# Banded attention behind a group norm: the last 32 token tiles of the statistics are turned on TensorE and summed from PSUM, the constants load behind them, and the first pair's scores are lowered row by row

## The chip, the cores and the metric

The program runs on the 8 cores of one Trainium2 chip. Every core does the same work on other rows, and no core waits for another one inside the program. The time of an execution is that of its slowest core in microseconds of device time, the median over the runs. In a core, TensorE (PE in the profile) multiplies matrices into PSUM, VectorE (DVE), ScalarE (ACT) and GpSimd (POOL) work on the elements, and SyncE (SP) only issues DMA transfers. Each engine runs its own list of instructions in order, and semaphores tie the lists together.

## The reference

`x` is 2 images of 128 x 256 tokens with 256 channels. The output is `x` plus an attention layer that is fed with the group-normed `x`:

```python
def _gn(v, G=32, eps=1e-5):
    g = v.reshape(B_, H_, W_, G, C_ // G)
    m = jnp.mean(g, axis=(1, 2, 4), keepdims=True)
    s = jnp.var(g, axis=(1, 2, 4), keepdims=True)
    return ((g - m) / jnp.sqrt(s + eps)).reshape(v.shape)
...
qkv = x2 @ w_in.T + b_in                    # x2: rows of 256 tokens, 256 channels
scores = jnp.einsum('bhid,bhjd->bhij', q, k) / jnp.sqrt(D)      # 4 heads of 64
scores = jnp.where(abs(i - j) <= 16, scores, -jnp.inf)
out = softmax(scores) @ v
y = out @ w_out.T + b_out
...
x = x + attention(_gn(x), w_in, b_in, w_out, b_out)
```

The mean and the variance of a group of 8 channels run over a whole image, so no row can be projected before the statistics of the image are known.

## The kernel before

**The two stages.** A core owns 32 of the 128 rows of its image. It reads its own rows and the 96 others for the statistics (33.5 MB), and only then projects, weighs and writes its own 32 rows, in 16 pairs of rows (512 tokens a pair). The second stage is one loop on each engine over the pairs `t`: TensorE does `project_v(t)`, `project_out(t - 2)`, `scores(t)`, `weigh_pair(t - 1)`, `project_q(t + 1)`, `project_k(t + 1)`. There the order is written out by hand and the engines wait for one another by counting semaphores.

**The statistics.** Tokens lie on the partitions. A unit is 32 token tiles of 128 tokens (4 MB), or 16 at the end. There are 2 own units and 5 others of 32 tiles, one of 16 tiles, and one of 16 tiles that is cut into two pieces by channels (`PIECES`, half of the channels each). They land in `stat_ring`, 3 slots of 4 MB; SyncE waits in `load_stat` until a slot is free. DVE takes the statistics of most groups with `bn_stats` (`take_stats`, L828), one instruction for a group of 8 channels over all tiles of a piece. ACT sums the rest (`HELP`: 8, 6 or 3 groups), each group with a sum and a sum of squares (`sum_stats`, L621). POOL makes deviations from a base mean and their squares (`deviations`), and TensorE adds all of it over the partitions into `ps_sums` (`meet_stats`). The own rows are also turned by TensorE (`turn_own`, L366), and ACT keeps them with channels on the partitions in `x_raw`.

**From the statistics to the first product.** `finish` (DVE) makes the last piece's deviations and squares, waits for `stats_met`, picks each channel's group with the 0/1 matrix `mine` (`sum_parts`, L850), adds up (L854), makes mean, variance and `rough` (the reciprocal of the root), and scales the weights of q into `w_hi` (L867). `project_first` then starts on TensorE. `keep_warm` issues products of `wo_hi` that nobody reads.

**The first pair.** After q's first projection ACT keeps the first half of q and DVE the second half (`keep_q_first`). After `scores(0)` DVE adds the mask to both rows at once (`mask_scores`, L916), finds the smallest value per query (`find_peaks`, L941; scores are negated), subtracts it row by row (`lower_scores`, L922). ACT exponentiates (`exponent`), and DVE divides (`divide_exps`, L980 to L984) and turns the result (L991). In the pair's shadow POOL makes the low parts of the next pairs' inputs (`x_low`, L781 and L785) and adds the output bias to the residual rows (`residual`, L772).

```python
            PIECES = [(u, range(KH)) for u in range(len(UNITS) - 1)]
            PIECES += [(len(UNITS) - 1, range(k, k + 1)) for k in range(KH)]
```

Of the kernel before, what the change touches and what calls it, by code (L numbers as in the profile page):

```python
# [27 lines left out]
HELP = {(32, 2): 8, (16, 2): 6, (16, 1): 3}  # L28

WARM_END, WARM_BEFORE = 8, (6, 0, 0)  # L30
# [3 lines left out]
def constants(seq, channels):  # L34
# [12 lines left out]
    return mask.reshape(P, -1), unit, mine  # L47


def banded_attention(nc, x_own, x_rest, w_in_t, w_out_t, b_in_c, b_out_r, mask_d, unit_d, mine_d, out):  # L50
# [21 lines left out]
    rest_units = (REST * SEQ // P - sum(TAIL)) // WHOLE  # L72
    UNITS = [WHOLE] * (own_units + rest_units) + list(TAIL)
    assert sum(UNITS) * P == (OWN + REST) * SEQ and own_units <= SLOTS and len(TAIL) <= SLOTS
    COUNT = sum(UNITS) * P * GS

    PIECES = [(u, range(KH)) for u in range(len(UNITS) - 1)]
    PIECES += [(len(UNITS) - 1, range(k, k + 1)) for k in range(KH)]
    OWN_PIECES, WHOLES = own_units, len(UNITS) - 1
# [7 lines left out]
    def source(piece):  # L87

        u, tiles = PIECES[piece]
        cols = slice(P * tiles.start, P * tiles.stop)  # L90
# [6 lines left out]
        if len(tiles) == KH:  # L97
            return tokens.rearrange("(p j) c -> p (j c)", p=P)
        return tokens.rearrange("(p j) c -> p j c", p=P)[:, :, cols]

    with ExitStack() as ctx:  # L101
# [9 lines left out]
        unit = sb("unit", [P, P])  # L111
# [27 lines left out]
        mine = sb("mine", [P, HG])  # L139
# [18 lines left out]
        def slot(piece):  # L158
            u, tiles = PIECES[piece]
            size = UNITS[u] * P * len(tiles)  # L160
            start = 0
            if piece >= WHOLES:

                start = (piece - WHOLES) % 2 * (WHOLE * C // 2)
                piece = WHOLES + (piece - WHOLES) // 2
            return stat_ring[:, piece % SLOTS, start:start + size].rearrange("p (j c) -> p j c", j=UNITS[u])

        def landing(piece):

            u, tiles = PIECES[piece]  # L170
            if u < own_units:
                return slot(piece).rearrange("p (n j) c -> p n (j c)", j=TT)
            if len(tiles) == KH:
                return slot(piece).rearrange("p j c -> p (j c)")
            return slot(piece)
# [84 lines left out]

        FIRST, LATE = 3, 2
        W_PARTS = [slice(0, C), slice(C, 2 * C), slice(2 * C, W3)]
        CONSTS = 3 + len(shares)

        block = ctx.enter_context(nc.Block())

# [811 lines left out]
```

## Time and profile before

| | us |
|---|---|
| median of 3 runs (380.21 to 381.10) | 380.98 |
| the profiled execution, its whole time | 379.96 |
| its span, from the first to the last instruction of the slowest core (core 5) | 378.4 |
| spans of the 8 cores | 377.5 to 378.4 |
| last instruction of the statistics on DVE, on core 5 | 113.4 |

All rows below are of core 5, and times count from the first instruction of its span. A row of the timeline has the start, the duration, the engine, the line of the kernel, the operation, what it writes and reads, the shapes, and how many instructions of that kind are merged in the row; in square brackets stands how long the engine had been idle and what ended that. A TensorE row counts passes: an f32 product other than a transpose has two.

### The profile page before, as it was taken

The page shows a single profiled execution, that of the slowest core. Times are in us where ns is not written, and L with a number is a line of the kernel's source. Part 1 is how long each engine was busy: PE and PEld are TensorE (multiplying, and loading weights), DVE is VectorE, ACT ScalarE, POOL GpSimd, SP SyncE. Part 2 cuts the span into 40 slices and gives each one's busy share as a digit, 9 for nine tenths or more (in the row PEclk, how much of TensorE's full clock was granted, in tenths as well). Part 3 has the DMA queues.
Part 4 walks back from the last instruction along what each step waited for, and adds up shares of the span by engine and source line. Part 5 has one row for each costly group of instructions (what it writes and reads, how often), then busy time and mean ns, then how long its engine had stood idle before and what let it go on. Part 6 is the DMA issues. An engine that isn't in the chain of part 4 may idle for free.

```text
span 378.4 us, 10788 instructions; the slowest of 8 cores (377.5 to 378.4 us)
## 1 busy us (share of the span) xinstructions
PE 293.0 (77%) x4259; PEld 248.6 (66%) x4259; DVE 273.9 (72%) x522; ACT 205.6 (54%) x442; POOL 140.0 (37%) x104
## 2 busy tenths in 40 slices
PE   0076631111068989999999999999999999999985
PEld 0064431111056768988889888898887988979884
DVE  0095858565997599887686776867768777698784
ACT  0089999655996556264363643636526355262450
POOL 1000010000013998728447274472744827420002
PEclk9999985555559999999999999999999999999999
DMA  7999999999980310304133041330412404124014
GB/s 188 317 342 359 340 340 336 336 347 322 280 234 11 105 56 3 94 20 113 38 79 108 6 113 38 79 103 12 113 48 66 111 8 113 53 63 112 5 37 133
DMA packets 25298, 52.80 MB, mean 140 GB/s; under 512 B 1056, under 2 KB 22048, under 8 KB 24480
## 3 DMA queue, kind: packets, MB, share of 16 engines
q1 hardware_dynamic: 25248, 52.12, 44.8%
q8 instruction: 34, 0.56, 0.6%
q14 instruction: 16, 0.13, 0.1%
HBM read 43.72 MB, written 8.39 MB: 138 GB/s over the span
## 4 chain that ended last, share of the span: by engine, by line
PE 63%; DMA 12%; issue 9%; DVE 9%; ACT 6%; POOLq 1%; SPq 0%; DVEq 0%; ACTq 0%
PE ring L349 43%; PE ps_y L349 10%; PE ps_o L349 8%; DMA stat_ring<-in_x_rest 7%; DVE lane_stat L828 5%; DMA mine<-in_mine 5%; ACT ring L621 2%; ACT x_raw L605 2%; PE ring L366 1%; ACT q_apart L657 1%; DVE score L922 1%; DVE x_raw L969 1%; POOLq L101 1%; ACT prob L669 0%; DVE prob L984 0%
## 5 line engine op out<-in xcount | busy, mean ns | idle before, releaser
L349 PE MATMUL ring<-xT,w_hi 128*128 128x512 f32 x384 | 122.9, 403 | 3.1 <-ACT q_apart L657 2.2
L828 DVE BATCH_NORM_STATS2 lane_stat<-stat_ring 128x6 f32<-128x256 f32 (+1 forms) x236 | 70.8, 378 | 41.3 <-DMA stat_ring<-in_x_own 22.3
L349 PEld LDWEIGHTS ring<-xT,w_hi 128*128 128x128 f32 x384 | 69.6, 188 | 24.9 <-issue 9.3
L349 PE MATMUL ring<-xT,w_lo 128*128 128x512 f32 x192 | 74.9, 396 | 0.0
L785 POOL TENSOR_TENSOR xT<-x_centred,xT 128x1024 fp32r<-128x1024 f32 x15 | 36.0, 2397 | 80.3 <-ACT xT L631 79.9
L686 ACT ACTIVATE oT<-ps_o 128x1024 fp32r<-128x1024 f32 x15 | 15.4, 1028 | 81.5 <-PE ps_o L349 80.2
L781 POOL TENSOR_SCALAR x_centred<-x_raw,neg_mean 128x512 f32<-128x512 f32 x30 | 54.9, 1840 | 6.0 <-DVE xT L890 6.0
L621 ACT ACTIVATE ring<-stat_ring,minus_first 128x256 f32<-128x256 f32 (+1 forms) x104 | 45.1, 434 | 12.1 <-DMA stat_ring<-in_x_rest 11.8
L772 POOL TENSOR_TENSOR x_raw<-x_raw,b_out 128x1024 f32<-128x1024 f32 x16 | 38.3, 2393 | 36.0 <-DVE probT L991 31.9
L349 PE MATMUL ps_y<-wo_hi,oT 128*128 128x256 f32 x256 | 49.1, 283 | 1.0 <-DVE x_raw L969 1.0
L657 ACT ACTIVATE q_apart<-ring,bq 64x512 f32<-64x512 f32 x62 | 42.3, 682 | 4.1 <-PE ring L349 3.4
L366 PE MATMUL ring<-unit,stat_ring 128*128 128x128 f32 x128 | 20.9, 300 | 27.4 <-DMA mine<-in_mine 20.1
L349 PEld LDWEIGHTS ps_y<-wo_hi,oT 128*128 128x128 f32 x256 | 40.7, 189 | 2.0 <-issue 1.2
L349 PEld LDWEIGHTS ring<-xT,w_lo 128*128 128x128 f32 x192 | 36.1, 188 | 8.4
L795 POOL TENSOR_TENSOR lane_moved<-lane_stat,first_mean 128x48 f32<-128x48 f32 (+3 forms) x9 | 2.6, 288 | 103.3 <-DVE lane_stat L828 53.8
L349 PE MATMUL ps_o<-lane_sum,share_one 128*128 128x16 f32 (+2 forms) x16 | 4.3, 346 | 46.8 <-ACT ring L621 46.8
L366 PEld LDWEIGHTS ring<-unit,stat_ring 128*128 128x128 f32 x128 | 15.5, 154 | 32.5 <-issue 32.5
L349 PE MATMUL ps_y<-wo_lo,oT 128*128 128x256 f32 x128 | 36.2, 283 | 0.0
L631 ACT ACTIVATE xT<-x_raw,neg_mean 128x512 fp32r<-128x512 f32 x32 | 21.4, 714 | 26.9 <-PE ring L349 26.9
L349 PEld LDWEIGHTS ps_o<-lane_sum,share_one 128*128 128x128 f32 x16 | 3.9, 299 | 48.0 <-issue 48.0
L349 PE MATMUL ring<-k_sb,q_apart 128*64 128x64 f32 x1024 | 33.4, 224 | 0.0
L349 PEld LDWEIGHTS ring<-k_sb,q_apart 128*64 128x64 f32 x1024 | 31.2, 138 | 2.9 <-issue 1.1
(79 smaller groups left out, 441.0 us busy)
## 6 DMA issues: line engine op xcount, KB each, us to landing
stat_ring<-in_x_rest SPq DMA_DIRECT2D x5, 4096.0 KB, 24.3
stat_ring<-in_x_own SPq DMA_DIRECT2D x2, 4096.0 KB, 23.1
x_raw<-in_x_own SPq DMA_DIRECT2D x16, 512.0 KB, 6.1
out<-x_raw SPq DMA_DIRECT2D x15, 512.0 KB
stat_ring<-in_x_rest SPq DMA_DIRECT2D x1, 2048.0 KB, 22.6
stat_ring<-in_x_rest SPq DMA_DIRECT2D x2, 1024.0 KB, 15.9
w_in<-in_w_in_t SPq DMA_DIRECT2D x1, 768.0 KB, 11.2
mask<-in_mask SPq DMA_DIRECT2D x1, 512.0 KB, 7.8
```

The lines of the kernel that those rows point to most:

```text
L101: with ExitStack() as ctx:
L349: return pe.matmul(o, l, r, start=start, stop=stop)
L366: last = pe.transpose(ring[:, done % (2 * KH), P * j:P * (j + 1)], slot(piece)[:, TT * pair + j, P * k:P * (k + 1)], unit[:])
L605: act.activation(x_raw[:, n // KH, n % KH].rearrange("c (p j) -> c j p", j=TT), ring[:, n % (2 * KH)].rearrange("c (j p) -> c j p", j=TT), ...
L621: act.activation(ring[:, done % (2 * KH), 0:UNITS[u] * GS].rearrange("p (j c) -> p j c", c=GS), slot(piece)[:, :, first:first + GS], funct ...
L631: last = act.activation(xT[:, t % 2, 0, k, HALO:HALO + RING], x_raw[:, t, k], ACT.Identity, bias=neg_mean[:, k:k + 1])
L657: last = act.activation(q_apart[lanes, m, :, e], ring[lanes, QV.start + m].rearrange("p (a b) -> p a b", b=QB), ACT.Identity, bias=bq[lane ...
L686: act.activation(oT[:, 0], ps_o[:], ACT.Identity).then_inc(ohi_made, 1)
L772: pool.tensor_tensor(residual_of(t), residual_of(t), b_out[:].unsqueeze(1).broadcast_to([P, TT, C]), ALU.add).then_inc(res_made, 1)
L781: last = pool.tensor_scalar(x_centred[:, k], x_raw[:, t, k], neg_mean[:, k:k + 1], None, ALU.add)
L785: pool.tensor_tensor(xT[:, h, 1, :, tokens], x_centred[:], xT[:, h, 0, :, tokens].bitcast(F32), ALU.subtract).then_inc(xlo_made, 1)
L828: last = dve.bn_stats(lane_stat[:, u, g].rearrange("p e s -> p (e s)"), slot(piece)[:, :, first:first + GS])
```

## The change

**Statistics.** The pieces by channels are gone. The units are now 2 own and 4 other ones of 32 tiles and two of 16 tiles (which share a slot), and the last 32 tiles come as 8 quads of 4 token tiles (512 KB each). TensorE turns each quad into two halves of 128 channels x 512 tokens in PSUM (`turn_quad`, 4 transposes a half, banks `half % 4`), and `bn_stats` takes 512 tokens of one channel from PSUM in one instruction (`take_half`); three of the 16 halves go to ACT (`sum_turned_half`). POOL and DVE make deviations and squares of these, and TensorE adds them over the channels of a group with `same_group` (`meet_turned`, `meet_rest`). What came by lanes is reduced earlier (`reduce_lanes`, after half 9), so `finish` needs one reduction in place of a product and a reduction.

**Clock.** 48 products of 128 columns stand ahead of unit 6 on TensorE and 16 of 256 columns ahead of the first quad, and 4 in place of 8 of 512 columns behind the statistics.

**Constants.** `unit` and `mine` are one transfer; `w_out`, `b_out` and `b_in` are issued behind the last quad, `w_in` is cut into two. So `bq`, `wo_hi`, `wo_lo` and the addition into `b_out` move behind the statistics too.

**First pair.** ACT keeps half of the lanes of each part of q and DVE the other half; mask, peak and subtraction go row by row (`lower_by_rows`); ACT exponentiates a row ahead of keeping the next part of q; `project_v(1)` waits for each part of q alone, and `project_k(1)` waits for the second row's mask.

```diff
-HELP = {(32, 2): 8, (16, 2): 6, (16, 1): 3}
-WARM_END, WARM_BEFORE = 8, (6, 0, 0)
+QUADS = 8
+BY_ACT = (1, 3, 5)
+LATE_QUADS = 2
+HELP = {32: 8, 16: 6}
+WARM_END, WARM_EARLY, WARM_BEFORE = 4, 48, 16
...
             load_stat(0)
-            for dst, src in ((unit, unit_d), (b_in, b_in_c), (mine, mine_d)):
-                sp.dma_start(dst[:], src).then_inc(first_in, 16)
-            for piece in range(1, SLOTS):
-                load_stat(piece)
-            for dst, src in ((b_out[:], b_out_r), (w_out[:], w_out_t.rearrange("(k p) n -> p k n", p=P))):
-                sp.dma_start(dst, src).then_inc(late_in, 16)
...
+            sp.dma_start(unit_mine[:], unit_mine_d).then_inc(first_in, 16)
+            for u in range(1, len(UNITS)):
+                load_stat(u)
+            wait_for_slot(QUAD_SLOT - SLOTS)
+            for q in range(QUADS):
+                sp.dma_start(quad(q), quad_source(q)).then_inc(quad_in[q], 16)
...
+            def turn_quad(q):
+
+                pe.wait_ge(quad_in[q], 16)
+                for k in range(KH):
+                    half = KH * q + k
+                    before = half - 2 * KH
+                    if before >= 0 and is_act(*HALVES[before]):
+
+                        pe.wait_ge(turned_summed, 2 * (BY_ACT.index(before // KH) + 1))
+                    elif before >= 0:
+
+                        pe.wait_ge(turned_taken, taken_before(before) + 1)
+                    for j in range(TT):
+                        first = C * j + P * k
+                        last = pe.transpose(half_bank(half)[:, P * j:P * (j + 1)], quad(q)[:, first:first + P], unit)
+                    last.then_inc(half_turned, 1)
...
+            for u in range(len(UNITS) - 1):
+                if u == len(UNITS) - 2:
+                    pe.wait_ge(warm_made, 1)
+                    keep_warm(WARM_EARLY, width=P)
+                meet_stats(u)
+            keep_warm(WARM_BEFORE, width=C)
+            pe.wait_ge(groups_set, 2)
+            for q in range(QUADS):
+                turn_quad(q)
+                if q == QUADS // 2 - 1:
+                    meet_stats(len(UNITS) - 1)
+            meet_turned(slice(0, QUADS - LATE_QUADS))
+            meet_rest()
+            meet_turned(slice(QUADS - LATE_QUADS, QUADS))
+            carry_bias()
             keep_warm(WARM_END)
...
+            def take_half(half):
+
+                q, k = HALVES[half]
+                dve.wait_ge(half_turned, half + 1)
+                dve.bn_stats(lane_turned[:, k, q].rearrange("p e s -> p (e s)"), half_bank(half)
+                             ).then_inc(turned_taken, 1)
...
+            def lower_by_rows(t):
+                dve.wait_ge(s_done, t + 1)
+                dve.wait_ge(mask_in, 16)
+                for s in range(TOGETHER):
+                    blocks = slice(HB * s, HB * (s + 1))
+                    dve.tensor_tensor(score[:, blocks],
+                                      ring[:, KS.start + s].rearrange("p (a b) -> p a b", b=KB),
+                                      mask[:].rearrange("p (a b) -> p a b", b=KB)[:, blocks], ALU.add
+                                      ).then_inc(first_masked[s], 1)
+                    dve.wait_ge(first_masked[s], 1)
+                    dve.tensor_reduce(peak[:, blocks], score[:, blocks], AX_X, ALU.min).then_inc(first_peak, 1)
+                    dve.wait_ge(first_peak, s + 1)
+                    lower_scores(t, s)
...
+            for half, (q, k) in enumerate(HALVES):
+                if not is_act(q, k):
+                    take_half(half)
+                if half == KH * (QUADS // 2 + 1) - 1:
+                    reduce_lanes()
             finish()
...
+                if tiles[0] == 0 and t == 1:
+                    pe.wait_ge(first_masked[1], 1)
```

Three places show how this moves instructions. The first is DVE from the landing of the fifth unit of the other rows to `finish`. Before, it stood like this (`stat_in0` is the semaphore of a landing in slot 0, `half_in` that of a piece by channels):

```order
L828 BN_STATS lane_stat<-stat_ring 128x6 [waits stat_in0]
L828 BN_STATS lane_stat<-stat_ring 128x6 x23
L828 BN_STATS lane_stat<-stat_ring 128x6 [waits stat_in1]
L828 BN_STATS lane_stat<-stat_ring 128x6 x25
L828 BN_STATS lane_stat<-stat_ring 128x6 [waits half_in0]
L828 BN_STATS lane_stat<-stat_ring 128x6 x12
L828 BN_STATS lane_stat<-stat_ring 128x6 [waits half_in1]
L828 BN_STATS lane_stat<-stat_ring 128x6 x12
L842 TENSOR_TENSOR lane_moved<-lane_stat,first_mean 128x26 [waits stat_taken]
L846 TENSOR_TENSOR lane_moved<-lane_moved 128x26 [waits last_dev]
L850 TENSOR_TENSOR sum_parts<-ps_o,mine 128x128 [waits base_kept,stats_met]
L854 TENSOR_REDUCE sums<-sum_parts 128x4 [waits fin_dve]
```

The same place of DVE after the change (`small_in` are the two units of 16 tiles, `half_turned` a half that TensorE has turned):

```order
L971 BN_STATS lane_stat<-stat_ring 128x6 [waits small_in0]
L971 BN_STATS lane_stat<-stat_ring 128x6 x25
L971 BN_STATS lane_stat<-stat_ring 128x6 [waits small_in1]
L971 BN_STATS lane_stat<-stat_ring 128x6 x25
L979 BN_STATS lane_turned<-ring 128x6 [waits half_turned] x8
L985 TENSOR_TENSOR sum_parts<-ps_o,unit_mine 128x128 [waits lanes_met]
L990 TENSOR_REDUCE sums_lanes<-sum_parts 128x4 [waits lanes_parted]
L979 BN_STATS lane_turned<-ring 128x6 [waits half_turned] x5
L1002 TENSOR_TENSOR moved_turned<-lane_turned,base 128x2x4 [waits turned_taken]
L1006 TENSOR_TENSOR moved_turned<-moved_turned 128x2x4 [waits last_dev]
L1009 TENSOR_REDUCE sums<-ps_o 128x4 [waits stats_met]
```

The wait for a whole unit of 4 MB became a wait for 2 MB, and 13 instructions on turned halves took the place of the last 26 on tokens.

The second place is TensorE around the end of the statistics. Before:

```order
L349 MATMUL ps_y<-wo_hi 128x512 x5
L349 MATMUL ps_o<-lane_stat,share_one 128x52 [waits stat_taken]
L349 MATMUL ps_o<-lane_moved,share 128x2x52 [waits squares_made]
L349 MATMUL ps_o<-lane_sum,share_one 128x2x3 [waits lane_summed]
L349 MATMUL ps_o<-lane_stat,share_one 128x26 [waits wo_high_made,stat_taken]
L349 MATMUL ps_o<-lane_moved,share 128x2x26 [waits last_dev]
L349 MATMUL ps_y<-wo_hi 128x512 x8
L349 MATMUL ring<-xT,w_hi 128x512 [waits x_kept,first_half_high,w_high_made0]
```

After the change, the last half's transposes and what follows them (`late_in` is the landing of `w_out` and `b_in`):

```order
L461 MATMUL ring<-unit_mine,stat_ring 128x128 [waits turned_summed]
L461 MATMUL ring<-unit_mine,stat_ring 128x128 x3
L400 MATMUL ps_o<-lane_turned,same_group 128x2x12 [waits turned_taken]
L400 MATMUL ps_o<-moved_turned,same_group_share 128x4x12 [waits turned_squared]
L400 MATMUL ps_o<-sum_turned,same_group 128x2x3 [waits turned_summed]
L400 MATMUL ps_o<-sums_lanes,unit_mine 128x4 [waits lanes_reduced]
L400 MATMUL ps_o<-lane_turned,same_group 128x2x4 [waits turned_taken]
L400 MATMUL ps_o<-moved_turned,same_group_share 128x4x4 [waits last_dev]
L400 MATMUL ps_y<-w_out,b_in 128x256 [waits late_in]
L400 MATMUL ps_y<-w_out,b_in 128x256
L400 MATMUL ps_y<-wo_hi 128x512 x4
L400 MATMUL ring<-xT,w_hi 128x512 [waits first_half_high,w_high_made0]
```

The product for the bias came in between the statistics and the first projection, with a wait for a transfer.

The third place is DVE in the first pair. Before:

```order
L905 TENSOR_SCALAR q_apart<-ring,bq 64x16x32 [waits apart_cleared,bq_made,q_done]
L905 TENSOR_SCALAR q_apart<-ring,bq 64x16x32
L951 STREAM_TRANSPOSE v_sb<-ring 128x2x16x32 [waits v_done]
L916 TENSOR_TENSOR score<-ring,mask 128x1024 [waits s_done,mask_in]
L941 TENSOR_REDUCE peak<-score 128x16 [waits s_masked]
L922 TENSOR_TENSOR score<-score,peak 128x512 [waits peak_found]
L922 TENSOR_TENSOR score<-score,peak 128x512
L980 TENSOR_REDUCE total<-prob 128x8 [waits exp_done]
```

After the change:

```order
L1060 TENSOR_SCALAR q_apart<-ring,bq 64x16x32 [waits apart_cleared,bq_made,q_done]
L1060 TENSOR_SCALAR q_apart<-ring,bq 64x16x32 [waits q_done]
L1185 TENSOR_TENSOR b_out<-ps_y,b_out 128x256 [waits bias_carried,b_out_in]
L1187 TENSOR_TENSOR wo_lo<-w_out,wo_hi 128x512 [waits wo_high_made]
L1115 STREAM_TRANSPOSE v_sb<-ring 128x2x16x32 [waits v_done]
L1074 TENSOR_TENSOR score<-ring,mask 128x512 [waits s_done,mask_in]
L1079 TENSOR_REDUCE peak<-score 128x8 [waits first_masked0]
L1086 TENSOR_TENSOR score<-score,peak 128x512 [waits first_peak]
L1074 TENSOR_TENSOR score<-ring,mask 128x512
L1079 TENSOR_REDUCE peak<-score 128x8 [waits first_masked1]
L1086 TENSOR_TENSOR score<-score,peak 128x512 [waits first_peak]
```

The additions into `b_out` and `wo_lo` came in ahead of turning v, and the second row's mask stands behind the first row's subtraction.

## Rows read from the trace of the kernel before

**Rows 1.** Chain that ended last: start us, us, what.
```profile
67.82 27.56 DMA stat_ring<-in_x_rest
95.47 5.79 DVE lane_stat L828 x18
...
117.19 1.23 PE ring L349 x4
...
135.52 0.69 ACT q_apart L657
```

**Rows 2.** Timeline of DVE, 82 to 114 us.
```profile
82.61 7.93 DVE L828 BATCH_NORM_STATS2 lane_stat<-stat_ring 128x6 f32<-128x256 f32 x24 [3.15 <-DMA stat_ring<-in_x_rest]
95.47 17.96 DVE L828 BATCH_NORM_STATS2 lane_stat<-stat_ring 128x6 f32<-128x256 f32 x76 [4.93 <-DMA stat_ring<-in_x_rest]
...
108.34 5.09 DVE L828 BATCH_NORM_STATS2 lane_stat<-stat_ring 128x6 f32<-128x128 f32 x26
```

**Rows 3.** Stretches: busy us (and count) of PE, PEld, DVE, ACT, POOL; PEclk, DMA share, GB/s.
```profile
82.00:94.00 12.00, 1.57 (x6) 1.36 (x6) 7.93 (x24) 7.96 (x32) 0.55 (x2) 0.50 0.97 325
...
104.00:106.00 2.00, 1.19 (x5) 0.94 (x5) 2.00 (x11) 2.00 (x12) 0.24 (x1) 0.50 0.83 197
```

**Rows 4.** DMA issues: KB each, median us to landing; and SyncE's timeline.
```profile
w_in<-in_w_in_t SPq DMA_DIRECT2D x1, 768.0 KB, 11.2
...
101.10 4.58 SPq L319 DMA_DIRECT2D w_in<-in_w_in_t  x1
```

**Rows 5.** Stretches of PE: busy us (count), PEclk, DMA share, GB/s.
```profile
28.00:48.00 20.00, 13.54 (x88) 1.00 1.03 345
54.00:56.00 2.00, 0.00 (x0) 0.71 0.89 311
112.00:113.00 1.00, 1.00 (x7) 0.56 0.39 160
```

**Rows 6.** Timeline of PE, the own rows' transposes.
```profile
20.07 4.24 PE L366 MATMUL ring<-unit,stat_ring 128*128 128x128 f32 x19 [20.07 <-DMA mine<-in_mine]
...
25.52 0.63 PE L366 MATMUL ring<-unit,stat_ring 128*128 128x128 f32 x4 [0.23 <-ACT x_raw L605]
```

**Rows 7.** Timeline of DVE, end of the statistics.
```profile
113.54 0.19 DVE L842 TENSOR_TENSOR lane_moved<-lane_stat,first_mean 128x26 f32<-128x26 f32 x1
...
114.67 0.29 DVE L850 TENSOR_TENSOR sum_parts<-ps_o,mine 128x128 f32<-128x128 f32 x1 [0.65 <-PE ps_o L349]
115.06 0.28 DVE L854 TENSOR_REDUCE sums<-sum_parts 128x4 f32<-128x128 f32 x1
```

**Rows 8.** Timeline of DVE in the first pair.
```profile
129.12 1.23 DVE L916 TENSOR_TENSOR score<-ring,mask 128x1024 f32<-128x1024 f32 x1 [0.84 <-PE ring L349]
...
132.15 1.93 DVE L922 TENSOR_TENSOR score<-score,peak 128x512 f32<-128x512 f32 x1
...
136.00 1.48 DVE L984 TENSOR_TENSOR prob<-prob,total 128x512 f32<-128x512 f32 x1
```

**Rows 9.** L922 over the whole span: duration ns min/median/max, first and last start.
```profile
L922 DVE TENSOR_TENSOR score<-score,peak x30: 678/692/2042, 132.1 to 348.6; 128x512 f32<-128x512 f32 x30
```

**Rows 10.** Timeline of POOL in the first pair.
```profile
124.70 2.41 POOL L785 TENSOR_TENSOR xT<-x_centred,xT 128x1024 fp32r<-128x1024 f32 x1 [0.21 <-POOL x_centred L781]
...
131.12 2.41 POOL L785 TENSOR_TENSOR xT<-x_centred,xT 128x1024 fp32r<-128x1024 f32 x1 [0.21 <-POOL x_centred L781]
...
134.13 2.80 POOL L772 TENSOR_TENSOR x_raw<-x_raw,b_out 128x1024 f32<-128x1024 f32 x1
```

**Rows 11.** Timeline of PE, the first pair's weighing.
```profile
141.34 2.09 PE L349 MATMUL ps_o<-probT,v_sb 32*64 32x64 f32 x128
```

**Rows 12.** Timeline of ACT in the first pair.
```profile
124.36 0.68 ACT L647 ACTIVATE k_sb<-ring,b_in 128x512 f32<-128x512 f32 x1
```

**Rows 13.** Instructions of DVE by form: count, busy us, mean ns, idle before.
```profile
L932 DVE TENSOR_TENSOR score<-ring,mask 128x512 f32<-128x512 f32 x2 | 1.4, 686 | 0.8 <-PE ring L349 0.8
...
L1007 DVE TENSOR_TENSOR wo_lo<-w_out,wo_hi 128x512 fp32r<-128x512 f32 x1 | 0.7, 731 | 0.0
```

More of the change, by code:

```diff
@@ L85, in banded_attention, with source @@
     out_pairs = out.rearrange("(n r) (t p) c -> p n (r t) c", p=P, r=TOGETHER)
-    def source(piece):
-        u, tiles = PIECES[piece]
-        cols = slice(P * tiles.start, P * tiles.stop)
+    def source(u):
         if u < own_units:
@@ L156, in banded_attention, with place, slot, landing @@
             pass
[L158 to L170, printed above, removed]
-            if u < own_units:
[L172 to L175, printed above, removed]
+        def place(u):
+            return sum(UNITS[:u]) // WHOLE, sum(UNITS[:u]) % WHOLE
+        def slot(u):
+            n, start = place(u)
+            return stat_ring[:, n % SLOTS, C * start:C * (start + UNITS[u])].rearrange("p (j c) -> p j c", c=C)
+        def landing(u):
+            if u < own_units:
+                return slot(u).rearrange("p (n j) c -> p n (j c)", j=TT)
+            return slot(u).rearrange("p j c -> p (j c)")
+        QUAD_SLOT = sum(UNITS) // WHOLE
+        def quad(q):
+            return stat_ring[:, QUAD_SLOT % SLOTS, C * TT * q:C * TT * (q + 1)]
         xT = sb("xT", [P, 2, 2, KH, HALO + RING + LINE], F32R)
@@ L609, in sum_stats @@
             def sum_stats(piece):
-                u, tiles = PIECES[piece]
+                u = piece
                 _, helped = groups_of(piece)
@@ L654, in keep_q @@
                 act.wait_ge(q_done, KH * t + m + 1)
-                for e in range(2):
+                for e in range(2 if t >= 1 else 1):
                     lanes = slice(D * e, D * (e + 1))
@@ L723, in _ @@
             act.wait_ge(apart_cleared, 1)
-            for m in range(KH - 1):
+            act.wait_ge(bq_made, 1)
+            for m in range(KH):
                 keep_q(0, m)
@@ L727, in _ @@
                 keep_k(0, m)
+            act.activation(wo_hi[:], w_out[:], ACT.Identity).then_inc(wo_high_made, 1)
             for t in range(PAIRS):
@@ L826, in take_stats @@
                 for g in range(taken.start, taken.stop):
-                    first = GS * g - P * tiles.start
+                    first = GS * g
                     last = dve.bn_stats(lane_stat[:, u, g].rearrange("p e s -> p (e s)"),
@@ L1016, in _ @@
             keep_q_first()
+            dve.wait_ge(bias_carried, 1)
+            dve.wait_ge(b_out_in, 16)
+            dve.tensor_tensor(b_out[:], ps_bias, b_out[:], ALU.add).then_inc(bias_added, 1)
+            dve.wait_ge(wo_high_made, 1)
+            dve.tensor_tensor(wo_lo[:], w_out[:], wo_hi[:].bitcast(F32), ALU.subtract).then_inc(wo_split, 1)
             for t in range(PAIRS):
```

313 lines of the change are left out of this document (196 added, 117 removed).

## The prediction

> **What bounds the kernel now.** I read the chain of waits first. Up to 117.2 us it runs through the statistics: the landing of the other rows until 95.4, then DVE, and from 117.19 TensorE's products, which carry it nearly to the end [rows 1]. So what ends the statistics earlier moves the whole second stage, which TensorE fills. The first product of the projection, at 117.19, is called F below.
>
> The timeline of DVE says why F is there. DVE waits for each 4 MB unit, takes it in 7.93 us and waits again; from 95.47, when the last whole unit is there, it works without a gap for 17.96 us, to 113.43 [rows 2]. The transfers are not what ends last there: they move 325 GB/s up to 94, and fall to 197 at 104 to 106 while the two pieces by channels arrive [rows 3], but DVE is then behind them. From 113.43 to F there are 3.76 us of short steps [rows 1, 7].
>
> **The change: the load.** `w_out` and `b_out` (256 and 128 KB by their shapes) leave the place ahead of the other rows. 393 kB at 325 GB/s are 1.2 us [rows 3], so the unit taken from 82.61 starts at 81.4 and is done at 89.3. The next 4 MB come as two halves, 6.45 us each at that rate: they land at 87.7 and 94.2. The eight quads end 12.9 us later, at 107.1.
>
> **The change: DVE.** The first unit of 16 tiles is there when DVE comes at 89.3, where it stood idle before until 95.47. 26 instructions on 128 values take 5.09 us [rows 2], so the two units end at 94.4 and 99.5. Then 13 halves of 512 values: 24 of 256 take 7.93 and 26 of 128 take 5.09, that is 0.33 and 0.196 each, 0.134 per 128 more, which extends to 0.60; 13 are 7.8 us. No row has `bn_stats` on PSUM. Below, the extension; above, a 512-wide operation that reads PSUM, 0.69 [rows 13], with 0.1 for a wait on TensorE, 0.79 or 10.3 us in all. I take 0.60, since the mask's 512 values include a second operand. `reduce_lanes` is the old product and reduction, 0.39 each from start to start [rows 7], 0.8 together. TensorE puts unit 7's six passes between the fourth and the fifth quad; six passes were 1.57 us at the slow clock [rows 3], and DVE then has little ahead, so I count 0.5 of idle time. 99.5 + 7.8 + 0.8 + 0.5 = 108.6. From the other side, the last quad lands at 107.1, its two halves are turned in about 0.63 us each [rows 6], and its last half is taken in 0.6: 109.0.
>
> **The change: TensorE.** The 48 narrow products start when unit 5's sums are in, near 91.4 (89.3, POOL's 0.55 and TensorE's own 1.57 [rows 3]). Transposes as wide started 0.22 us apart at first (4.24 for 19) and four in 0.63 later [rows 6]: 48 are 6 to 10.6 us. With unit 6's passes and 16 more products the first quad is turned from about 100, or 104 if the slow spacing lasts for most of them. DVE is free at 99.5, so I add 0.5 to the 108.6: statistics end at 109.1, 4.3 earlier than 113.43. ACT's three halves run beside.
>
> Whether the transposes keep up hangs on the clock. Between 28 and 48 us TensorE did 88 transposes and nothing else, at a granted clock of 1.00 (2.4 GHz), and it fell to 0.50 (1.2 GHz) in 54 to 56, when it did nothing; it rose in 112 to 113, behind the products that nobody reads [rows 5]. So I let the quads run at 2.4 GHz: 1.3 us each, below the 1.6 of their transfer. The Trainium skill (TensorE: Matmul & The Clock Gate, Part 4: PE-mode transpose) says that the full clock does not engage for transposes, because they do not count as busy in the same way. This trace does not agree for 28 to 48 us [rows 5]; the rule is the fourth case below.
>
> **The change: from the last half to F.** `finish` has one reduction where it had a product and a reduction: 0.39 less [rows 7], 3.4 in place of 3.76, and F is 112.5. The products for the bias and four idle ones lie beside DVE's 2.1 us from the reduction (115.06) to F [rows 1, 7]. The constants follow the last quad: q's weights, 256 KB, by 108, `w_out` and `b_in` by 109, the rest of `w_in` by 110.5, at 325 GB/s. They are wanted at 112.0, 110.3 and 112.5, so the cover is 1.3 to 4 us. Had they landed as `w_in` did, 11.2 us after an issue at 101.1 [rows 4], q's weights would come at 112.3 and cost 0.3.
>
> **The change: the first pair.** TensorE's path gains. The chain shows ACT keeping the second part of q of pair 1 from 135.52 to 136.21, and TensorE waiting for it [rows 1]; now `project_v(1)` needs only the first part at once, which ACT has earlier. But `weigh_pair(0)`, at 141.34 [rows 11], needs DVE's divided rows, and DVE does not gain. POOL's two-operand instructions stand in its way: the subtraction L922 took 1.93 us while L785 ran from 131.12 to 133.53, against a median of 0.69, and L984 took 1.48, to 137.48, while L772 ran until 136.93 [rows 8, 9, 10]. Such an operation of DVE with both operands in SBUF waits for POOL. With POOL's times unchanged against F, L984 of row 0 ends at 137.5 again. And `wo_lo` (0.73 [rows 13]), also with both operands in SBUF, now comes behind `wo_hi`, which ACT makes after its last piece of k (124.36 and 0.68 [rows 12]), so near 125.8, inside L785's 124.70 to 127.11, so it ends near 127.7. Turning v then ends where the mask began before, 129.1, and row 0's subtraction comes at 129.1 + 0.69 + 0.1 + 0.69 + 0.1 = 130.7, up to 131.1 if the old gap ahead of the first peak stays (0.4 more). That is just ahead of L785 at 131.12. `project_k(1)` then waits about 0.6 us for the second row's mask, inside what TensorE gained. I count 0 for the pair; the bounds are 0.7 gained (that ACT step off the path and DVE undisturbed) and the second case's 1.9 lost.
>
> The Trainium skill (SBUF — State Buffer, SBUF: two separate sides) says that the pair of ports is held for a whole instruction by whichever of such a DVE operation and a GpSimd one starts first, and that the other fully blocks. L922's 1.93 us beside L785 agrees [rows 8, 10]; by the rule those 0.4 us decide the second case below.
>
> **Sum.** 4.3 + 0.4 + 0 = 4.7. On the profiled execution: 378.4 - 4.7 = 373.7 of span, and with the 1.6 around it (379.96 - 378.4) 375.3. The median of the runs is 1.0 above that execution, so 376.3 there.
>
> **The cases** (all against the median, 380.98):
> 1. As summed: 376.3, or 375 to 377.4 with half a microsecond at each of landing and DVE. Chance 0.5. Better than that 0.1: landing at 340 GB/s instead of 325 is 1.1 earlier, and an undisturbed first pair 0.7 more, 374.5.
> 2. The first pair collides. If row 0's subtraction starts after L785, it ends at 134.1 instead of 131.4; the second mask, `project_k(1)` at 135.0, and then row 1's subtraction behind L772 follow, and weighing starts near 143.2 instead of 141.3. Cost 1.9: 378.2. For it speaks the margin of 0.0 to 0.4 us, against it that DVE is first in every count above. Chance 0.2.
> 3. DVE's work on halves is dearer than extended, 0.79 each: 2.5 later, 378.8. That contains the case that the change only moves work from landing to DVE. Chance 0.12.
> 4. The clock is not held through the quads. Eight transposes at 0.22 are 1.8 us, eight quads with unit 7's passes 15.8; from 100 they end near 115.8 and the statistics near 116.4, 3.0 after 113.43. Less the 0.4 of `finish`, 2.6 lost: 383.6, slower than before. It decides where a transpose costs more than 0.16: below that the quads end before 111. For it speaks that TensorE stands at 0.50 for all of 82 to 94 [rows 3], against it rows 5. Chance 0.08; the Trainium skill's rule above would make it the likeliest.
>
> Faster by over 0.3% (1.1 us, about what a measurement of this kernel can tell from no change) are cases 1 to 3 except for mixtures of 2 and 3: 0.85. Within: 0.07. Slower: 0.08. The range leaves out half of the better outcomes, the mixtures and case 4: 374.0 to 379.2.
>
> **What would show it.** In the changed profile: DVE's unit of 16 tiles starts within 0.5 us of the end of unit 5, near 89.4; `bn_stats` on 512 values is 0.6 from start to start; TensorE's clock is 1.00 from before the first quad; the last half ends at 108.6 to 109.6 and F is at 112 to 113; L1086 of row 0 takes 0.7, not 2; weighing starts 24.2 after F, as before (141.34 - 117.19). The prediction is wrong if F lies elsewhere by over a microsecond, or if that distance is not 24.2.

## The result, and the profile after

The changed kernel takes 383.44 us (median of 6 runs, 382.47 to 385.12) against 380.99 for the kernel before beside it: a ratio of 1.0076, 95% interval 1.006 to 1.0092. It is slower by 2.4 us; 376.3 was forecast. In one of the six runs of e1 below (397.16 us; the other five have a median of 377.75) and in two of the eleven runs of the kernel before beside e1 to e4, cores of one die ran at a lower clock for long, and the ratios leave these runs out.

The profiled execution took 384.92 us. I read core 5 first, since all rows of before are of core 5. This is its chain of waits (start us, us, what), up to the quads; [rows 1] answers to it.

```profile
58.56 22.79 DMA stat_ring<-in_x_rest
89.59 1.57 PE ps_o L400 x6
91.16 10.19 PE ps_y L400 x48
101.35 1.35 PE ps_o L400 x6
102.69 2.94 PE ps_y L400 x16
105.63 1.76 PE ring L461 x16
```

Before, this stretch of the chain belonged to DVE. Now it belongs to TensorE, and its longest piece is the 48 idle products on `ps_y`. The timeline of DVE on the same core (start us, us, instructions; in brackets the idle time before and what ended it) answers to [rows 2, 7]:

```profile
81.44 17.97 DVE L971 BATCH_NORM_STATS2 lane_stat<-stat_ring 128x6 f32<-128x256 f32 x76 [4.24 <-DMA stat_ring<-in_x_rest]
106.17 3.69 DVE L979 BATCH_NORM_STATS2 lane_turned<-ring 128x6 f32<-128x512 f32 x6 [6.76 <-PE ring L461]
110.94 1.30 DVE L979 BATCH_NORM_STATS2 lane_turned<-ring 128x6 f32<-128x512 f32 x2 [1.08 <-PE ring L461]
...
112.73 3.08 DVE L979 BATCH_NORM_STATS2 lane_turned<-ring 128x6 f32<-128x512 f32 x5
115.92 0.17 DVE L1002 TENSOR_TENSOR moved_turned<-lane_turned,base 128x8 f32<-128x8 f32 x1
```

DVE takes unit 5 and the two units of 16 tiles without a gap, to 99.4, as forecast. Then it stands for 6.76 us until TensorE has turned the first half. On the eight cores this wait is 6.6 to 7.7 us. The statistics end at 115.92 instead of 113.54 [rows 7]. What TensorE did meanwhile stands in the timeline of its products (PE) and weight loads (PEld):

```profile
90.80 10.36 PEld L400 LDWEIGHTS ps_y<-wo_hi 128*128 128x128 f32 x48
90.87 10.48 PE L400 MATMUL ps_y<-wo_hi 128*128 128x128 f32 x48
...
102.39 3.24 PE L400 MATMUL ps_y<-wo_hi 128*128 128x256 f32 x16
...
117.48 1.27 PE L400 MATMUL ps_y<-wo_hi 128*128 128x512 f32 x4
...
119.04 2.49 PE L400 MATMUL ring<-xT,w_hi 128*128 128x512 f32 x8 [0.30 <-DVE w_hi L1022]
```

The 48 narrow products take 0.218 us each, and so do their weight loads (10.36 for 48). The 16 products of twice the width take 0.20 each; on core 0, where the clock was 0.50 for all of them, 0.235 (3.76 for 16). Twice the width costs little there. The stretches of core 5 (busy us and count of PE, PEld, DVE, ACT, POOL; PEclk; DMA share; GB/s) show the clock, beside [rows 3, 5]:

```profile
92.00:101.00 9.00, 9.00 (x44) 9.00 (x43) 7.41 (x39) 6.70 (x36) 1.13 (x4) 0.50 0.99 330
102.50:105.00 2.50, 2.50 (x14) 2.50 (x14) 0.00 (x0) 0.00 (x0) 0.00 (x0) 0.53 0.97 331
106.00:109.00 3.00, 2.84 (x25) 2.42 (x23) 2.83 (x5) 1.45 (x4) 0.00 (x0) 1.00 1.03 352
```

On core 5 it is 0.50 (1.2 GHz) throughout the narrow products, though they follow each other without a gap, and 1.00 (2.4 GHz) for the quads.

**Why slower and not equal.** Core 5's span is 378.4 us, as it was before: F, the first projection product, is 1.85 us later (119.04 against 117.19 [rows 1]), and what lies behind F is as much shorter (0.70 of it ahead of the first weighing; where the rest lies was not traced). But core 5 is one of the better ones. On the eight cores F is 1.5 to 5.6 us later than on the same core before, and the median of their spans went from 378.0 to 380.0 us; over the six runs it is 378.7 to 380.0, against 377.9 to 379.0 over the 22 runs of the kernel before beside e5 to e12. And the slowest core counts. Before, the cores were at 377.5 to 378.4; now:

```profile
core 0: 383.3 us, clock 0.911
...
core 2: 381.4 us, clock 0.915
core 3: 378.2 us, clock 0.928
```

On cores 0, 2 and 6 the clock fell again at 118.0, 116.7 and 116.9 us, between the quads and the first pair. A low clock at that place is not new. In the kernel before it was 0.50 on cores 0, 2, 3 and 6 until 116.6 to 119.5 us, and F came 4.5 to 4.6 us behind the statistics there, against 3.65 on cores 4, 5 and 7. One stretch of its core 0:

```profile
116.00:117.00 1.00, 1.00 (x4) 0.81 (x3) 0.62 (x5) 1.00 (x3) 0.00 (x0) 0.50 0.00 0
```

The first weighing moved little with it then: 28.1 us behind the statistics in place of 27.8. In the changed kernel it can cost more. The stretch 117 to 121 of core 0, and its idle products at the end with F behind them:

```profile
117.00:121.00 4.00, 3.28 (x12) 2.70 (x13) 2.17 (x11) 1.10 (x3) 1.80 (x1) 0.62 0.03 6
```
```profile
118.71 2.05 PE L400 MATMUL ps_y<-w_out,b_in 128*128 128x256 f32 x4
120.20 2.27 PE L400 MATMUL ps_y<-wo_hi 128*128 128x512 f32 x4
122.27 3.20 PE L400 MATMUL ring<-xT,w_hi 128*128 128x512 f32 x8
```

F waits there for nothing but TensorE's own queue. It comes 4.57 us behind the end of the statistics (117.70), against 3.12 on core 5. With the pair that late against POOL, the forecast's second case also occurs on this core. Its DVE, and then its POOL:

```profile
135.82 2.25 DVE L1086 TENSOR_TENSOR score<-score,peak 128x512 f32<-128x512 f32 x1
137.99 0.68 DVE L1074 TENSOR_TENSOR score<-ring,mask 128x512 f32<-128x512 f32 x1
```
```profile
135.10 2.42 POOL L908 TENSOR_TENSOR xT<-x_centred,xT 128x1024 fp32r<-128x1024 f32 x1 [0.21 <-POOL x_centred L904]
```

On core 5 the same subtraction starts ahead of POOL's, which begins at 132.90, and takes 0.69:

```profile
132.32 0.69 DVE L1086 TENSOR_TENSOR score<-score,peak 128x512 f32<-128x512 f32 x1
```

From the end of the statistics to the first weighing it is 29.2 us on cores 0 and 2, where both happened, 26.8 on core 6, where only the clock fell, and 26.6 on cores 1, 3, 4, 5 and 7, where neither did. Of the 4.9 us by which core 0 is longer than core 5, 0.8 is a later landing, 0.9 a longer wait for the first turned half, 1.45 the way to F, 1.2 the way from F to the weighing and 0.5 lies behind it.

### The profile page after: what moved, and what is told of

Read it like the earlier page. It is cut to its first block, busy times and chain, and to the rows that moved or that the text cites. A ratio compares the mean times of both kernels' runs of the same rounds, so it can differ in the third digit from the quotient of the medians.

```text
span 383.3 us, 11043 instructions; the slowest of 8 cores (378.2 to 383.3 us)
## 1 busy us (share of the span) xinstructions
PE 312.0 (81%) x4379; PEld 268.6 (70%) x4379; DVE 275.2 (72%) x515; ACT 202.3 (53%) x423; POOL 140.7 (37%) x109
## 4 chain that ended last, share of the span: by engine, by line
PE 68%; DMA 11%; issue 9%; ACT 6%; DVE 5%; DVEq 0%; SPq 0%; ACTq 0%
PE ring L400 42%; PE ps_y L400 15%; PE ps_o L400 8%; DMA stat_ring<-in_x_rest 6%; DMA unit_mine<-in_unit 4%; ACT w_lo L723 2%; ACT x_raw L707 2%; PE ring L417 1%; ACT q_apart L774 1%; PE ring L461 1%; DVE lane_turned L979 1%; DVE score L1086 1%; DVE x_raw L1133 1%; ACT prob L786 0%; ACT w_lo L738 0%
## 5 line engine op out<-in xcount | busy, mean ns | idle before, releaser
L971 DVE BATCH_NORM_STATS2 lane_stat<-stat_ring 128x6 f32<-128x256 f32 (+1 forms) x212 | 62.9, 378 | 36.7 <-DMA stat_ring<-in_x_own 20.1
L400 PEld LDWEIGHTS ring<-xT,w_hi 128*128 128x128 f32 x384 | 70.7, 190 | 24.4 <-issue 8.6
L723 ACT ACTIVATE w_lo<-stat_ring,minus_first 128x256 fp32r<-128x256 f32 (+1 forms) x88 | 40.7, 464 | 8.4 <-DMA stat_ring<-in_x_rest 8.2
L417 PE MATMUL ring<-unit_mine,stat_ring 128*128 128x128 f32 x128 | 20.8, 298 | 25.9 <-DMA unit_mine<-in_unit 18.6
L417 PEld LDWEIGHTS ring<-unit_mine,stat_ring 128*128 128x128 f32 x128 | 15.4, 153 | 31.1 <-issue 31.1
L400 PE MATMUL ps_o<-probT,v_sb 32*64 32x64 f32 x1920 | 31.4, 218 | 0.0
L400 PE MATMUL ps_o<-lane_sum,share_one 128*128 128x16 f32 (+1 forms) x12 | 3.1, 341 | 33.4 <-ACT w_lo L723 33.4
L918 POOL TENSOR_TENSOR lane_moved<-lane_stat,first_mean 128x48 f32<-128x48 f32 (+2 forms) x8 | 2.4, 295 | 75.9 <-DVE lane_stat L971 45.6
## 6 DMA issues: line engine op xcount, KB each, us to landing
stat_ring<-in_x_rest SPq DMA_DIRECT2D x4, 4096.0 KB, 24.6
```

Source lines behind the costliest of these rows:

```text
L400: return pe.matmul(o, l, r, start=start, stop=stop)
L417: last = pe.transpose(ring[:, done % (2 * KH), P * j:P * (j + 1)], slot(piece)[:, TT * pair + j, P * k:P * (k + 1)], unit)
L723: act.activation(trash(done)[:, 0:UNITS[u] * GS].rearrange("p (j c) -> p j c", c=GS), slot(piece)[:, :, first:first + GS], function, bias= ...
L971: last = dve.bn_stats(lane_stat[:, u, g].rearrange("p e s -> p (e s)"), slot(piece)[:, :, first:first + GS])
```

## The experiments

Theory Q, the queue: the 48 narrow products stand in TensorE's program ahead of sums and transposes for which VectorE waits, and that is the loss. Rivals: C, the clock (without them the quads run at 1.2 GHz), and P, the first pair. Ratios are to the kernel before, run beside each group, with 95% intervals.

**e1: without the 48.**

```diff
-WARM_END, WARM_EARLY, WARM_BEFORE = 4, 48, 16
+WARM_END, WARM_EARLY, WARM_BEFORE = 4, 0, 16
```

> Changed kernel without the 48 narrow idle products (the 16 of 256 columns ahead of the quads stay). Theory Q, the queue: the 48 products hold TensorE for 10.5 us ahead of the last 32-tile sums and of the quads, and that is VectorE's idle time of 6.6 to 7.7 us. Then the sums of the first 16-tile unit run at about 95.5, the 16 products end near 100.5, the first quad is turned by 101.5, VectorE idles 1.5 to 2.5 us there, the first projection product comes 4.5 to 5.5 us earlier than in the changed kernel and the time is 377.5 to 379.5. Rival C, the clock: without them the quads are turned at 1.2 GHz (0.213 us per transpose, 64 of them 13.6 us), the first projection product comes at the changed kernel's time or up to 2 us later, 383 to 386. Rival P, the first pair: the loss lies behind the first projection product, nothing changes, 382.5 to 384.

378.09 us, ratio 0.9909 (0.9889 to 0.9929). TensorE and DVE of core 5:

```profile
96.88 3.39 PE L400 MATMUL ps_y<-wo_hi 128*128 128x256 f32 x16
100.11 3.37 PE L461 MATMUL ring<-unit_mine,stat_ring 128*128 128x128 f32 x28
```
```profile
100.82 3.69 DVE L979 BATCH_NORM_STATS2 lane_turned<-ring 128x6 f32<-128x512 f32 x6 [0.34 <-PE ring L461]
```

DVE's wait falls from 6.76 to 0.34 us (0.15 to 1.1 on the eight cores, less than the 1.5 to 2.5 expected). F is at 112.5 to 115.3 on the eight cores, and the clock rises between 98.6 and 101.3. Theory Q holds; C and P, which gave 382.5 or more, fall.

**e2: half as many, twice as wide** (the same columns).

```diff
-WARM_END, WARM_EARLY, WARM_BEFORE = 4, 48, 16
+WARM_END, WARM_EARLY, WARM_BEFORE = 4, 24, 16
-                    keep_warm(WARM_EARLY, width=P)
+                    keep_warm(WARM_EARLY, width=C)
```

> Changed kernel with 24 idle products of 256 columns in place of the 48 of 128: the same columns. If a product of 128 columns costs what one of 256 does (0.21 us at 1.2 GHz, by the rows of the changed kernel: 48 in 10.48 us, 16 in 3.24 us), they take 5.1 us, from 91 to 96, the sums follow to 97.4, the 16 products to 101, the first quad is turned at about 101.5; VectorE idles 2 to 3 us and the time is 378 to 380 (theory Q). If the price is by the column, they take 10.5 us and the time stays at 383.4. Rival C: fewer products, clock later, 383 to 386; theory Q lets the clock rise at about 95 to 98, ahead of the first quad.

374.95 us, ratio 0.9834 (0.9818 to 0.9849), better than expected. Core 5, TensorE, DVE and a stretch:

```profile
90.70 4.14 PE L400 MATMUL ps_y<-wo_hi 128*128 128x256 f32 x24
...
97.44 1.91 PE L461 MATMUL ring<-unit_mine,stat_ring 128*128 128x128 f32 x16
...
106.26 1.06 PE L461 MATMUL ring<-unit_mine,stat_ring 128*128 128x128 f32 x8 [0.71 <-DMA stat_ring<-in_x_rest]
```
```profile
99.16 3.67 DVE L979 BATCH_NORM_STATS2 lane_turned<-ring 128x6 f32<-128x512 f32 x6
```
```profile
92.00:101.00 9.00, 8.36 (x66) 7.84 (x65) 9.00 (x42) 7.98 (x38) 1.13 (x4) 0.94 1.00 331
```

The clock rises at 92.2 to 96.4, while they run or just behind; DVE no longer waits ahead of the quads; the last quad is turned when it has landed. The price was not by the column: on core 3, where the clock was 0.50 for nearly all of them, these 24 took 5.47 us, and 24 narrow ones take 5.36 (e7 below). The weight loads alone fill that time for the narrow ones (10.36 us for 48), so I put the price down to them; no run tells it apart from a price by the product. Whether number or width let the clock rise, e7 and e8 tell. Run again with the fourth group (e11), it took 376.05, ratio 0.9864 (0.9846 to 0.9883), above the 374.2 to 375.6 expected.

> The run with 24 idle products of 256 columns once more, beside the two others of this call: 374.2 to 375.6 again.

The two agree less well than their intervals suggest, so a step of 0.3% between two groups is not to be read.

**e3: no idle product ahead of the quads.**

```diff
-WARM_END, WARM_EARLY, WARM_BEFORE = 4, 48, 16
+WARM_END, WARM_EARLY, WARM_BEFORE = 4, 0, 0
```

> Changed kernel without any idle product ahead of the quads (neither the 48 nor the 16). Theory Q: the first quad, landed at 95.3, is turned at about 97, the transposes raise the clock themselves some microseconds later as they do on the core's own tokens, VectorE goes on at 99.5 without a gap, and only the landing of the last quad at 106 bounds it: first projection product at about 112.5 to 113.5, time 376 to 378.5. Rival C: transposes alone do not raise the clock here; 64 of them take 13.6 us and what VectorE waits for it comes at 0.85 us a half; first projection product at 116 to 118 at the low clock, which the first pair then pays as well: 381 to 385.

376.15 us, ratio 0.9858 (0.9843 to 0.9873): nearly all of the gain without any warming. The clock rose during the transposes, on cores 1 and 5 at 98.0 and 98.4, on the six others only at 103.3 to 105.3. Core 0 shows what that costs (its stretches, then DVE):

```profile
102.50:105.00 2.50, 2.50 (x15) 2.50 (x13) 1.57 (x3) 0.48 (x1) 0.00 (x0) 0.50 1.00 303
...
106.00:109.00 3.00, 2.45 (x23) 2.23 (x22) 2.82 (x6) 1.45 (x4) 0.30 (x2) 1.00 0.82 272
```
```profile
102.82 0.70 DVE L979 BATCH_NORM_STATS2 lane_turned<-ring 128x6 f32<-128x512 f32 x1 [0.15 <-PE ring L461]
103.67 0.70 DVE L979 BATCH_NORM_STATS2 lane_turned<-ring 128x6 f32<-128x512 f32 x1 [0.15 <-PE ring L461]
106.08 1.30 DVE L979 BATCH_NORM_STATS2 lane_turned<-ring 128x6 f32<-128x512 f32 x2 [1.70 <-PE ring L461]
```

Halves at the low clock come 0.85 us apart, so DVE waits 0.15 for some of them and 1.70 behind the sums of unit 7. Rival C is right that the quads are turned cold there, and wrong about the price. The Trainium skill (TensorE: Matmul & The Clock Gate, Part 4: PE-mode transpose) says that the full clock does not engage for transposes; this run does not agree, since on cores 1 and 5 TensorE had nothing but transposes and unit 6's six passes of sums behind it when the clock rose (on the other cores unit 7's passes too). It also bears on e1, which keeps the 16 products and was no faster (377.75 us): at the low clock they hold back the first quad, which is turned from 98.8 to 100.1 us there and from 95.0 to 96.5 here.

**e4: the 48 narrow ones one place earlier**, where TensorE is idle.

```diff
-                if u == len(UNITS) - 2:
+                if u == len(UNITS) - 3:
```

> Changed kernel with the 48 narrow products one place earlier in TensorE's program: ahead of the sums of the last 32-tile unit instead of those of the first 16-tile unit, where TensorE waits from 78.4 to 89.5 in the changed kernel. Nothing is left out. Theory Q: they run from 78.4 to 89, nothing waits for them, the 16 products end at about 100.5 and the rest is as without the 48: 377.5 to 379.5. Rival C, the clock: the products no longer stand close ahead of the quads, the clock rises later and the time is 382 to 386. If the mere number of products counts, 383.4.

377.58 us, ratio 0.9904 (0.9891 to 0.9916). The same 10.48 us of work, core 5:

```profile
77.22 10.48 PE L400 MATMUL ps_y<-wo_hi 128*128 128x128 f32 x48
88.73 0.58 PE L400 MATMUL ps_o<-lane_sum,share_one 128*128 128x16 f32 x2 [1.02 <-ACT w_lo L723]
```

Nothing is taken out, and 5.9 us are gone from the changed kernel's 383.44: their place in the queue was the loss, not their number.

**e7 and e8: number and width apart.** e7 has 24 narrow products, e8 has 48 wide ones (each by one line against e2).

```diff
-                    keep_warm(WARM_EARLY, width=C)
+                    keep_warm(WARM_EARLY, width=P)
```

> The run with 24 idle products ahead of the first 16-tile unit's sums, but of 128 columns instead of 256. Price by the instruction: 24 times 0.218 us, 5.2 us, so TensorE's queue is free at the same time as with 256 columns at the low clock. If the width matters for the clock, it stays at 1.2 GHz through them as it did through the 48 narrow ones, the sums end near 97.4, the 16 products near 100.8 and the first quad is turned at 101.5 instead of 99: 377 to 378.5. If the number of products matters and not their width, the clock rises as with 256 columns and the time is 374.2 to 375.6.

```diff
-WARM_END, WARM_EARLY, WARM_BEFORE = 4, 24, 16
+WARM_END, WARM_EARLY, WARM_BEFORE = 4, 48, 16
```

> 48 idle products of 256 columns, twice the columns of the changed kernel's 48. If width is what was wrong with these, the clock rises 2.3 to 5.7 us behind the first, the rest run at 0.117 us each and all end after 7 to 8.5 us, near 98 to 99.5, against 10.5 us for half the columns; first quad turned at 101 to 102, time 375.5 to 378.5. If the number of products in the queue is the whole of it, 10.2 us and 383.

e7: 378.10 us, ratio 0.9923 (0.9898 to 0.9948). e8: 378.29, ratio 0.9936 (0.9915 to 0.9958). Core 5 of e7, then of e8:

```profile
91.40 5.36 PE L400 MATMUL ps_y<-wo_hi 128*128 128x128 f32 x24
```
```profile
90.16 8.41 PE L400 MATMUL ps_y<-wo_hi 128*128 128x256 f32 x48
```

Narrow products cost 0.22 us each and leave the clock where it is (in e7 it rises at 100.2 to 103.3, when the 16 wide ones have begun). With e2, which differs from e7 in the width alone, that puts the early rise down to the width and not to the number. Wide ones raise it after some microseconds and then cost less: 48 of them, with twice the columns, are out of the way 2.1 us sooner than the changed kernel's 48.

**e5: two idle products behind each of quads 1 to 6** (on e2), against the clock's fall behind the quads.

```diff
                 turn_quad(q)
+                if 1 <= q < QUADS - 1:
+                    keep_warm(2, width=C)
```

> The run with 24 idle products of 256 columns ahead of the quads (374.95 us), with two further idle products of 256 columns behind each of quads 1 to 6. There the granted clock fell at 109.5 to 110.1 on three of eight cores and came back 3.4 us later; on those the first projection product came 4.2 us behind the last half instead of 3.1, but the first weighing only 0.2 us later. If the fall comes of TensorE's idle time between the quads, no core's clock falls before the first projection product, all have 3.1 us there, and the time is 374 to 375, since little of the fall reached the end. Rival: the products stand in the queue ahead of transposes for which VectorE waits, the halves end 0.5 to 1.5 us later, 375.5 to 376.5.

375.17 us, ratio 0.9849 (0.9828 to 0.987): no difference to e2. Half a miss: on cores 0 and 2 the clock fell all the same, at 109.6 and 110.5, so filling those gaps is not enough to hold it. What the fall costs is small where it lasts 3.4 us: on core 0 F is 3.9 us behind the statistics, and the first weighing 26.8, against 26.6 where it held.

**e6: the first pair's mask and peaks for both rows at once** (on e2), as before the change.

```diff
-                for s in range(TOGETHER):
...
-                                      ).then_inc(first_masked[s], 1)
...
+                dve.tensor_tensor(score[:], ring[:, KS].rearrange("p s (a b) -> p (s a) b", b=KB),
...
+                dve.tensor_reduce(peak[:], score[:], AX_X, ALU.min).then_inc(first_peak, 1)
```

> The run with 24 idle products of 256 columns (374.95 us), with the first pair's mask and peaks taken for both rows in one instruction each, as before the change; the rest of the change stays. Theory Q puts the whole loss of the changed kernel ahead of the first projection product and gives row by row nothing: first weighing 23.4 to 24.2 us behind the first projection product (23.45 with rows), 374.5 to 375.5. Rival P, the first pair row by row costs something (collisions with GpSimd's instructions): without it 0.5 to 1.5 us less, 373.5 to 374.4. Rival P2, it gains: 0.5 to 1.5 us more, 375.5 to 376.5.

375.47 us, ratio 0.9854 (0.9832 to 0.9876): not to be told from e2. The first weighing comes 24.6 us behind F where the clock holds (cores 0, 1 and 7), instead of 23.45, and outside the 23.4 to 24.2 expected: row by row does bring 1.1 us there. DVE of core 1 in e2, then in e6:

```profile
124.40 0.69 DVE L1086 TENSOR_TENSOR score<-score,peak 128x512 f32<-128x512 f32 x1
...
126.59 1.37 DVE L1086 TENSOR_TENSOR score<-score,peak 128x512 f32<-128x512 f32 x1
```
```profile
125.68 3.11 DVE L1083 TENSOR_TENSOR score<-score,peak 128x512 f32<-128x512 f32 x2
```

Taken whole, the two subtractions meet POOL's instruction and take 3.11 us. From the weighing to the end it is then 234.7 to 235.9 us, against 235.4 to 237.3 in e2: what comes early is mostly given back later. Where, I did not trace.

**e12: without the 16 products ahead of the quads** (on e2).

```diff
-WARM_END, WARM_EARLY, WARM_BEFORE = 4, 24, 16
+WARM_END, WARM_EARLY, WARM_BEFORE = 4, 24, 0
```

> The run with 24 idle products of 256 columns (374.95 us), without the 16 directly ahead of the quads. There the 16 end 1.7 us before VectorE turns to the quads, so they hold nothing up: if the 24 raise the clock and the transposes keep it, the time is the same, 374.2 to 375.6. Rival: the clock falls during the quads, transposes cost 0.213 us again and the first projection product comes 1 to 3 us later on those cores: 375.8 to 378.

377.06 us, ratio 0.9894 (0.988 to 0.9908), against 376.05 for e11 beside it. The rival holds: on four of eight cores the clock fell during the quads, at 99.6 to 101.7. Core 0:

```profile
96.00:101.00 5.00, 2.64 (x23) 2.23 (x22) 5.00 (x23) 4.91 (x23) 0.57 (x2) 1.00 0.99 338
101.00:104.50 3.50, 3.50 (x18) 3.35 (x17) 2.63 (x5) 0.47 (x2) 0.00 (x0) 0.51 0.99 339
```

Before it fell, TensorE had worked for about half of the time. Behind the 24, the 16 products hold up nothing and keep the clock: they are worth about 1 us, though the two intervals just overlap.

**e10: eight idle products at the end instead of four** (on e2).

```diff
-WARM_END, WARM_EARLY, WARM_BEFORE = 4, 24, 16
+WARM_END, WARM_EARLY, WARM_BEFORE = 8, 24, 16
```

> The run with 24 idle products of 256 columns (374.95 us), with eight idle products of 512 columns behind the statistics as in the kernel before, in place of four. The prediction took the four as 0.36 us saved at the full clock. If so: first projection product 0.6 us later on cores whose clock holds (four products at 0.233 us, of which 0.3 us were waiting), 375.2 to 375.8. Rival: eight keep the clock up through the first pair, or the fall comes with a longer busy stretch behind it, and the slowest core gains: 374 to 374.8.

Inconclusive for the four products saved. 393.22 us, ratio 1.0329 (1.0307 to 1.0352), far above what was expected. In all seven runs two or more of the cores had a lower clock for most of the second stage (cores 0 and 1 of the profiled one: 0.81 from 119 to 281 us), which none of the eight runs of e11 and e12 beside it shows. So here it came with the eight products; how, no run shows. The other cores of that execution tell a little. Core 3:

```profile
110.40 2.19 PE L400 MATMUL ps_y<-wo_hi 128*128 128x512 f32 x8
112.43 0.85 PE L400 MATMUL ring<-xT,w_hi 128*128 128x512 f32 x3
```

F is 3.6 us behind the end of the statistics on cores 3, 5 and 7 instead of 3.1, and the first weighing 26.6, the same as with four. On the five others the clock fell to 0.50 at 109.3 to 110.9 us all the same, F is 5.2 behind the statistics and the first weighing 29.6 to 30.2. So the rival, that eight keep the clock up, fails.

## Why the prediction was wrong

**The load: right.** Unit 5 starts at 81.44 (forecast 81.4). The two units of 16 tiles land at 87.5 and 93.8 (87.7 and 94.2), the last quad at 106.0 (107.1).

**DVE's own work: right.** The units of 16 tiles follow without a gap and end at 99.4 (99.5). A half on 512 values from PSUM is 0.61 us from start to start (3.69 for 6), so 13 are 7.9 (7.8). The third case, 0.79, did not occur.

**TensorE: the step that failed.** "With unit 6's passes and 16 more products the first quad is turned from about 100, or 104 if the slow spacing lasts for most of them." It was turned from 105.5 on core 5 and 106.8 on core 0. Two things were wrong in it. I took the 48 products from between the two spacings of a transpose, 6 to 10.6 us, and assumed that they raise the clock as transposes had done [rows 6]; they took 10.48, the dear end, since narrow products did not raise it. And the "104" was not the sum of its own terms: from 91.4, 10.6 for the 48, 1.6 for unit 6's passes and 3.4 for 16 more products at 0.21 make 107.0. Done to the end, that sum has DVE wait from 99.5 to 107.0, 7.0 us more than the 0.5 counted, and 376.3 becomes 383.3. The rival that I gave for this side, the fourth case, has the right size (383.6) for another reason: the quads themselves ran at the full clock, on core 5 from the first, and the transposes kept up with DVE. "Clock 1.00 from before the first quad" held on core 5 (up at 104.8) and four others, not on core 0 (107.8) nor on cores 2 and 6. e1, e2 and e4 show the step directly: with the queue free, DVE waits 0 to 1.1 us there and the statistics end at 108.0 to 111.1, against 109.1 in the forecast.

**The sums between the quads: too small.** I counted 0.5 us of idle time for unit 7's passes; it was 1.08 on core 5.

**From the last half to F: right where the clock holds.** 3.2 us on core 5, from the end of the last half at 115.81 (3.4). Where it fell, F is 4.2 to 4.6 us behind the statistics. The forecast did not have that; it was worked out from core 5 of the kernel before, and that kernel's cores 0, 2, 3 and 6 already showed it.

**The first pair: its distance missed, by the bound that was given.** Weighing is 23.45 us after F on the cores whose clock held, not 24.2: 0.7 gained, the lower bound. That it met the bound is luck, since the bound asked for a DVE undisturbed by POOL. On core 5 row 0's subtraction did come just ahead of POOL's, as counted, but row 1's took 1.35 us, and row 0's division waited for POOL's addition of the bias:

```profile
136.87 2.01 DVE L1148 TENSOR_TENSOR prob<-prob,total 128x512 f32<-128x512 f32 x1
```
```profile
135.93 2.41 POOL L895 TENSOR_TENSOR x_raw<-x_raw,b_out 128x1024 f32<-128x1024 f32 x1
```

POOL's addition took 2.41 us in place of 2.80 [rows 10], so the division ended 19.8 us after F, not 20.3 as forecast; that is about two thirds of the 0.7. On cores 0 and 2 the second case occurred as described, L1086 behind POOL's instruction, where a low clock had made the pair late; 24.6 and 24.7 there, less than the 26 that the case had counted.

The sum on core 5, from the forecast's F of 112.5: 6.3 more for DVE's wait (6.76 less the 0.5 counted), 0.6 for unit 7's passes, 0.3 less for DVE's own work and the way to F together, is 119.1; measured 119.04.

## What to carry to other kernels

Work that nobody reads is only free where its engine would otherwise idle: in an in-order queue it stands ahead of all that follows, so add the queue up at the low clock, term by term, to the first instruction that someone waits for. At the low clock price such products one by one and not by their columns: 24 of 256 columns raised the clock and cost 4.1 us on core 5, 48 of 128 did not and cost 10.5. And ask first whether they are needed: without any ahead of the quads (e3, 376.15 us) the kernel is as fast as with 24 wide ones and 16 more (e11, 376.05). With that one step mended the change is worth 4.9 to 6.3 us against the kernel before (e11 and e2, the fastest version here). On eight cores look at all of them: core 5, on which the forecast was built, had lost nothing here, the median core about 1 to 2 us, and the slowest one set the time.

## What the runs showed of the hardware

A product of 128 columns with its own 128x128 weight load took 0.218 us at 1.2 GHz (48 in 10.48), one of 256 columns 0.235 (16 in 3.76 on core 0). Back-to-back products of 128 columns left the granted clock at 0.50 for 10.5 us on all eight cores; it rose during or just behind products of 256 columns (e2, e8) and during transposes of 128 (e3). Width alone is no warrant: on core 0 of the kernel before, TensorE went without a gap through six products of 512 columns, the sums and eight more of 512 from 108 to 117 us, and the clock rose only at 118.5. After the quads it fell on some cores and not on others in the same execution, which none of the runs settles; a fall of 3.4 us there moved the first weighing by 0.2 us, while the one of 6.8 us on cores 0 and 2 of the changed kernel came with a collision, and 2.6 us, as did the falls of 6.6 and 6.8 us on core 1 of e3 and core 6 of e12.
